# Scatter of a mixture-of-experts layer: another order of slot tiles and token tiles, and five stores

### What does this kernel compute?

```python
T, D, E, K = 1024, 256, 32, 4          # tokens, width, experts, experts per token
C = ceil(1.25 * T / E)                 # 40 slots of each expert
Xp = x[slots_token].reshape(E, C, d)   # the tokens that stand in the slots
G, U = einsum('ecd,edi->eci', Xp, W_gate), einsum('ecd,edi->eci', Xp, W_up)
Y  = einsum('eci,eid->ecd', silu(G) * U, W_down)
Yf = Y.reshape(E*C, d) * slots_w[:, None]
out = zeros((T, d)).at[slots_token].add(Yf)      # the scatter
return out + shared                    # then: X + gate * this
```

### What was edited?

Seven slot tiles instead of eight are taken ahead, and for the first five token tiles only, after the packs of pairs 0 to 11. After the late packs, token tiles are finished one after another: three slot tiles each for the first five, all ten for the last three. The last token tile is summed in bank 4, and its matmuls wait until ScalarE has read the turned hidden rows that stood there. VectorE waits for single token tiles for the last two, for both tiles of a bank before that. X is stored in five parts, the last two of one token tile each.

```diff
-        FULL = TILES_S - 2
+        FULL, AHEAD_T = TILES_S - 3, 5
+        acc = lambda t: g.ps[:, LASTB, 0:D] if t == NT - 1 else g.ps[:, ACC + t // 2, D * (t % 2):D * (t % 2) + D]
...
-        XTB, GU, HTB, Y, SHB, ACC = 0, 2, 4, 6, 4, 0
+        XTB, GU, HTB, Y, SHB, ACC, LASTB = 0, 2, 4, 6, 4, 0, 4
...
-                for b in range(B):
-                    sp.wait_ge(fin_ok, 2 * b + 2)
-                    sp.dma_start(out_v[:, 2 * b:2 * b + 2, :], g.X[:, 2 * b:2 * b + 2, :]).then_inc(stored, 16)
-                sp.wait_ge(stored, 16 * B)
+                out_parts = ((0, 2), (2, 4), (4, 6), (6, 7), (7, 8))
+                for first, end in out_parts:
+                    sp.wait_ge(fin_ok, end)
+                    sp.dma_start(out_v[:, first:end, :], g.X[:, first:end, :]).then_inc(stored, 16)
+                sp.wait_ge(stored, 16 * len(out_parts))
...
-                acc = lambda t: half_bank(ACC, t)
                 def scatter(t, n):
                     for part in range(2):
                         mm = pe.matmul(acc(t), STT[:, n, t * P:(t + 1) * P], YP[:, n, part, :],
-                                       start=(t % 2 == 0 and n == 0 and part == 0),
+                                       start=((t % 2 == 0 or t == NT - 1) and n == 0 and part == 0),
                                        stop=(n == TILES_S - 1 and part == 1), skip_group_check=True)
                     return mm
                 pe.wait_ge(st_ok, TILES_S)
                 pe.wait_ge(h_ok, PAIRED)
                 pe.wait_ge(d_pack[0], N_PACK[0])
-                for t in range(NT):
+                for t in range(AHEAD_T):
                     for n in range(FULL):
                         scatter(t, n)
                 pe.wait_ge(d_pack[1], N_PACK[1])
                 for t in range(NT):
-                    for n in range(FULL, TILES_S):
+                    if t == NT - 1:
+                        pe.wait_ge(hp_ok, PAIRED)
+                    for n in range(FULL if t < AHEAD_T else 0, TILES_S):
                         mm = scatter(t, n)
                     mm.then_inc(acc_ps, 1)
...
-                for b in range(B):
-                    dve.wait_ge(acc_ps, 2 * b + 2)
-                    for t in (2 * b, 2 * b + 1):
-                        dve.scalar_tensor_tensor(out=g.X[:, t, :], in0=g.ps[:, ACC + b, D * (t % 2):D * (t % 2) + D],
-                                                 scalar=fin_gate[:, 0:1], in1=g.X[:, t, :], op0=ALU.mult,
-                                                 op1=ALU.add).then_inc(fin_ok, 1)
+                for t in range(NT):
+                    dve.wait_ge(acc_ps, t + 1 if t >= NT - 2 else t // 2 * 2 + 2)
+                    dve.scalar_tensor_tensor(out=g.X[:, t, :], in0=acc(t), scalar=fin_gate[:, 0:1],
+                                             in1=g.X[:, t, :], op0=ALU.mult, op1=ALU.add).then_inc(fin_ok, 1)
```

### Where does the old version spend its time?

The page is one execution under the profiler, slowest core; times in us unless marked ns, Lnnn a source line. Parts: engine busy times, 40 slices in busy tenths (PEclk is TensorE's granted clock), DMA queues, the critical chain, the costliest instruction groups (busy, mean ns, idle before and its releaser), DMA issues. The chain is left out here.

```text
span 464.9 us, 8843 instructions
## 1 busy us (share of the span) xinstructions
PE 433.2 (93%) x2723; PEld 275.7 (59%) x2723; DVE 301.6 (65%) x880; ACT 252.3 (54%) x629; POOL 195.2 (42%) x196
## 2 busy tenths in 40 slices
PE   5895999989988999999999999999999999899996
PEld 2574787777744555555555555655568763544476
DVE  3989799965257757668676767767743658346613
ACT  3593436455344776766677776776666242155500
POOL 3540304040525546565456555546643516444000
PEclk9996999999999999999999999999999989999999
DMA  7734000000204343433324334112200699698202
GB/s 249 221 94 101 3 0 2 1 1 18 52 0 114 71 101 80 107 98 72 98 74 103 83 81 111 45 45 59 65 17 1 176 297 317 180 192 251 70 30 92
DMA packets 61449, 43.81 MB, mean 94 GB/s; under 512 B 22956, under 2 KB 54503, under 8 KB 61415
## 3 DMA queue, kind: packets, MB, share of 16 engines
q1 hardware_dynamic: 60646, 41.04, 33.3%
q0 software_dynamic: 768, 2.36, 2.6%
HBM read 27.25 MB, written 2.23 MB: 63 GB/s over the span
## 5 line engine op out<-in xcount | busy, mean ns | idle before, releaser
L1206 POOL TENSOR_TENSOR W1T<-W1T,inv 128x512 f32<-128x512 f32 x64 | 66.6, 1041 | 79.2 <-DVE inv L1261 79.2
L1150 ACT ACTIVATE W1T<-ps,low 128x256 f32<-128x256 f32 x128 | 59.6, 471 | 30.8 <-DVE low L1255 30.8
L276 POOL TENSOR_TENSOR rot<-rot 128x512 f32<-128x512 f32 x48 | 61.1, 1273 | 26.8 <-DMA rot<-rot 26.8
L1255 DVE TENSOR_REDUCE low<-ps 128x2 f32<-128x512 f32 x64 | 44.1, 689 | 39.1 <-PE ps L1065 38.5
L1158 ACT ACTIVATE W2T<-ps 128x512 f32<-128x512 f32 x64 | 38.2, 597 | 7.2 <-PE ps L1073 5.1
L1073 PE MATMUL ps<-ident,W1T 128*128 128x128 f32 x256 | 41.1, 283 | 0.9 <-POOL W1T L1206 0.8
L256 DVE TENSOR_TENSOR rot<-ps,sinq 128x512 f32<-128x512 f32 x48 | 33.2, 691 | 13.4 <-PE ps L243 11.2
L1073 PEld LDWEIGHTS ps<-ident,W1T 128*128 128x128 f32 x256 | 27.8, 141 | 23.7 <-issue 20.7
L243 PE MATMUL ps<-XH,CH 128*128 128x512 f16 x96 | 36.4, 379 | 0.9 <-DVE XL L862 0.9
L243 PE MATMUL ps<-XL,CH 128*128 128x512 f16 x96 | 36.4, 379 | 0.0
L243 PE MATMUL ps<-XH,CL 128*128 128x512 f16 x96 | 36.4, 379 | 0.0
(11 more groups left out here) (248 smaller groups left out, 872.6 us busy)
## 6 DMA issues: line engine op xcount, KB each, us to landing
rot<-rot SPq DMA_DIRECT2D x64, 128.0 KB, 2.3
rot<-rot SPq DMA_DIRECT2D x64, 64.0 KB, 2.0
EGU<-in_L_ffn_W_gate_dram SPq DMA_DIRECT2D x8, 384.0 KB, 5.7
EGU<-in_L_ffn_W_up_dram SPq DMA_DIRECT2D x8, 384.0 KB, 5.9
ED<-in_L_ffn_W_down_dram SPq DMA_DIRECT2D x8, 384.0 KB, 6.8
rot<-in_L_ffn_W_dram SPq DMA_DIRECT2D x2, 1024.0 KB, 8.0
WQ<-in_L_xattn_Wq_dram SPq DMA_DIRECT2D x8, 256.0 KB, 2.9
WO<-in_L_xattn_Wo_dram SPq DMA_DIRECT2D x8, 256.0 KB, 3.1
```

The source lines that it names most:

```text
L276: pool.tensor_tensor(g.RO[:, n, x, :], g.RO[:, n, x, :], g.TC[x][:, :], ALU.add).then_inc(g.sum_ok, 1)
L1150: e = act.activation(PB[t % 2][:, h, :], g.ps[:, SC + t % 2, h * S:(h + 1) * S], ACT.Exp, bias=low[:, t % 2, h:h + 1], scale=-1.0, accum_o ...
L1206: pool.tensor_tensor(PB[t % 2][:, :, :], PB[t % 2][:, :, :], inv[:, t % 2, :].unsqueeze(2).broadcast_to([P, 2, S]), ALU.mult).then_inc(nor ...
L1255: dve.tensor_reduce(low[:, t % 2, :], g.ps[:, SC + t % 2, :].rearrange("p (h s) -> p h s", h=2), AX.X, ALU.min).then_inc(low_ok, 1)
```

### How long did it take before?

| What | Value |
|---|---|
| median of 3 runs | 469.13 us (466.77 to 469.39) |
| the profiled execution | 466.79 us, span 464.9 us |
| granted TensorE clock, mean | 0.985 of full speed |
| TensorE busy | 433.2 us, 93% of the span |
| VectorE busy | 301.6 us, 65% |
| scatter matmuls (L1681) | 160, 17.6 us |

### What was predicted before the run?

The prediction took TensorE to set the end in the last 24 us, with 160 scatter matmuls unchanged in count; gains of 0.9 + 0.45 + 0.4 = 1.75 us led to a forecast of 467.2 us, range 465.0 to 468.9.

### Faster or slower?

Run time stayed within half a per cent, down by 0.42%.

| What | Before | After |
|---|---|---|
| median of 20 runs | 468.56 us (466.29 to 470.51) | 466.12 us (464.31 to 468.41) |
| ratio after to before | | 0.9958, 95% interval 0.9941 to 0.9975 |
| profiled span | 464.9 us | 465.9 us |

The kernel became faster by 0.42%, about 2.0 us (468.56 x 0.0042), with an interval of 1.2 to 2.8 us; the two medians lie 2.44 us apart, which is inside that interval. The span of its profiled execution is nevertheless 1.0 us longer than that of the one before. This comes from upstream of the change: the last eight down products, the last work that both kernels do alike, start at 444.62 us where they started at 441.79, so 2.83 us later. It was 464.9 - 441.79 = 23.11 us and is 465.9 - 444.62 = 21.28 us: 1.83 us shorter.

What follows compares the result with a forecast made beforehand.

Steps and rivals of the forecast that it cites:

- The start: Ahead of the first scatter matmul: waiting for pair 11's packs instead of pair 12's starts the scatter at about 442.9, 0.9 us sooner.
- The late packs: Mid-scatter, after 70 matmuls: TensorE asks for them at 450.6 us, they land at 449.3, so no wait, by 1.3 us.
- The additions: VectorE behind the last scatter matmul: one addition into X follows instead of two, 0.44 us, saving 0.45 us.
- The last store: End of the kernel: the final store of X is 128 KB instead of 256 KB, landing an estimated 0.4 us sooner.
- Starting the other stores early: Stores of X before the last one: they move off the end; no time of their own in the sum.
- The strongest way to slower: Mid-scatter: late packs land say 4 us after 450.6 with TensorE idle, time about 471.4 us; slower by over 1%: 0.02.

### Why was the prediction right, and which of its terms were off?

The forecast was 467.2 us in a range of 465.0 to 468.9, with a gain of 1.75 us added up from three terms. Taken from the median of the three runs before, 469.13 us, that sum gives 467.4 us; the 0.2 us more in the forecast have no term. Measured were 466.12 us and a ratio of 0.9958, a gain of about 2.0 us (1.2 to 2.8). The time alone proves little: the kernel before has a median of 468.56 us over 20 runs, so a change without any effect would have come inside the range too. What bears the prediction out are the traces. The tail, from the last eight down products of the experts to the end, shrank by 1.83 us in the traces (23.11 to 21.28 us).

The cause: the 160 scatter matmuls cost the same (17.63 us before, 17.64 us after), but they begin 0.98 us sooner, and what follows the last of them is 0.85 us shorter. With the count of slot tiles alone changed from eight to seven, the tail was 22.12 us, so that 0.99 us of the gain came; with eight slot tiles put back and the rest left changed, the stretch from the first scatter matmul to the end stayed short, 20.31 us, against 20.26 us in the changed kernel and 21.11 us before.

- **The start, forecast as 0.9 us: 0.98 us, right in these traces.** Before, TensorE waited 0.92 us after its last down product for the pack of the thirteenth pair of experts (pair 12), the copy of its rows into the scatter's operand; waiting only for pair 11's, it did not wait. The forecast took this wait for a fixed amount, and that it met the measured one is in part luck. The wait is set by how far SyncE's queue lags with the packs, some 0.7 us an issue: with eight slot tiles in the otherwise changed kernel pair 12's first pack went out 0.67 us after its rows were finished, where it was 0.02 us before, and the wait was 1.55 us.
- **The late packs, forecast to land 1.3 us before they are needed: right that they cause no wait, wrongly worked out.** The forecast added 1.74 us to the end of the last pack issue, but that duration runs from the issue's start, so for the profile before the landing was put about 0.7 us too late. Against that, the queue itself moves: its last issue ended 447.60 - 441.79 = 5.81 us after the start of the down products before, 450.81 - 444.62 = 6.19 us in the changed kernel and 448.98 - 442.10 = 6.88 us with four stores, and none of the three waited for the late packs. In the changed kernel the margin comes out near the forecast all the same, because the landing put too late and the queue's later end nearly cancel: the last issue began at 450.1 us, with 2.01 us to landing (measured with three token tiles ahead) an estimated 452.1 us, and TensorE came to these packs at about 445.64 + 70 x 0.110 = 453.3 us, so 1.2 us later. When only three token tiles went ahead, TensorE idled 1.38 us for them and the tail grew by 1.59 us.
- **The additions, forecast as 0.45 us: 0.39 us.** The forecast divided a run of eight back-to-back additions (3.50 us) by eight. One alone takes 0.48 us and two take 0.88 us, so leaving one out behind the last matmul is worth 0.40 us. The token tile before the last is added at 461.14 us while TensorE goes on with the last one, which is why the last one has another bank: the Trainium skill, page "PSUM — Partial Sum Buffer", section "PSUM bank collisions raise a hardware error", asks that accesses of two engines to one bank be kept apart by semaphores. No run here tried the two in one bank without a wait.
- **The last store, estimated as 0.4 us: 0.46 us.** The forecast worked the 0.4 us out from no row of a smaller store, so that it came out close is in part luck. A store of 128 KB took 1.7 us from issue to landing, one of 256 KB 2.2 us. With the last 256 KB stored at once the tail was 21.80 us, 0.52 us longer. The Trainium skill, page "DMA: Bandwidth & Descriptors", section "Anatomy of one DMA — SWDGE (gpsimd) path", has a fixed part of about 2.0 us and a part of bytes / 436e9 that scales; an estimate by that page is 0.30 us for 128 KB. That section is about DMAs issued by GpSimd; the stores here, issued by SyncE, saved 0.5 us for that size, and the 1.7 us of a whole store of 128 KB are less than its fixed part.
- **Starting the other stores early** was given no time in the forecast, rightly: with four stores, of which three left while the scatter ran, the tail was still 0.52 us longer than with five.

The strongest way to slower that the forecast named, late packs with TensorE idle, did not happen; it is real, but it took two token tiles fewer ahead to bring it about.

### What carries over to other kernels?

In a stage like this one, where the bottleneck engine works without a gap and its work stays the same (17.63 us and 17.64 us), a reordering can gain only at the two ends: what the engine waits for before its first instruction, and what follows its last. Make the first wait depend on as few transfers as the work taken ahead allows, size that work so that it covers the remaining transfers, and keep the last piece small on every engine behind it; of the additions and the stores only the last ones counted here, however early the others went. When the gain is smaller than the spread of the runs, measure it in the trace from the last instruction that both kernels have in common.

### What did the runs show that was not expected?

The queue of SyncE, which issues the packs (the copies of each pair's rows), has little room: 18 pack issues in 12.94 us in the changed kernel are 0.72 us each, and five issues of two pairs take 3.6 us where two pairs come in 2 x 2.22 us. It catches up by under 0.9 us in two pairs, so a delay at its beginning can still be there at the end. In the kernel before, the run of its last 35 pack issues began 20.64 us ahead of the last eight down products and ended 5.81 us after their start; in the changed kernel with four stores it began 18.53 us ahead and ended 6.88 us after.

The profiled execution of the changed kernel came 2.83 us later to the tail, though nothing ahead of it was changed. A good part of that is TensorE's clock. The rows by stretch (busy us of PE, PEld, DVE, ACT and POOL, each with its count of instructions, then the granted clock, the DMA share and GB/s), first of the kernel before, then of the changed one:

```profile
370.00:380.00 10.00, 9.06 (x75) 7.92 (x73) 3.77 (x16) 4.65 (x10) 3.59 (x3) 0.96 1.14 311
380.00:390.00 10.00, 9.92 (x28) 4.10 (x27) 9.09 (x67) 3.25 (x5) 2.60 (x4) 0.87 1.02 290
```

```profile
370.00:380.00 10.00, 9.15 (x75) 8.15 (x73) 4.64 (x18) 4.02 (x8) 4.63 (x4) 0.88 1.15 310
380.00:390.00 10.00, 9.91 (x24) 5.16 (x24) 6.79 (x58) 2.79 (x5) 1.27 (x1) 0.78 1.05 297
```

TensorE was busy for over 9 of each 10 us in both, and the granted clock was 0.88 and 0.78 of full speed where it had been 0.96 and 0.87: the lower of its two levels, 1.2 of 2.4 GHz, lasted longer. By these rows 3.4 us of full speed are missing in the 20 us instead of 1.7, so an estimated 1.7 us were lost; in the timelines a group of matmuls near the beginning of this stretch starts 1.04 us later than before (374.90 us for 373.86), and one at its end 2.65 us later (390.97 for 388.32). The change does not bring this with it each time: in 15 of the 20 runs of the changed kernel the mean granted clock was 0.985, as in the profile before, and 0.982 in the profiled one; in the traces of four variants of it (eight slot tiles, four stores, the last two token tiles added together, three token tiles ahead) 1.7 us are missing as before, and their last down products start at 441.65 to 442.12 us. Why the clock was lower for longer in this execution is not known from these runs. It is the reason to compare the tails and not the spans.
